# Cross-attention block and RWKV block on eight cores: the scan by halves of the key channels, and norms read from PSUM

## What was changed

- The scan's unit becomes two value channels and half of the key channels (2 x 2 tiles x 100 steps, again 400 elements, again 16 units). Units 0 to 7 need only tiles 0 and 1 of v, k, r and the decay. Each unit has four spread matmuls of 200 columns (before two of 400) and two collect matmuls of 200 columns (before one of 400). The decay is written to two banks, one for each half.
- TensorE's order: the first mixing group and its three products; the decay; tiles 0 and 1 of v and k; then spreads, among which stand the second mixing group and the product for r, tiles 2 and 3 of v, r, tiles 2 and 3 of k, and the gate.
- v's rounded part is written by ScalarE from PSUM and the rest of it by VectorE from PSUM, a half at a time; before, VectorE made both from the copy in SBUF.
- Both layer norms read PSUM: the residual is added by TensorE (a matmul by the identity), the down product is split into two banks of 256 columns, and the SBUF copy of x1 and x2 is made by VectorE behind the scaling. The up product has three banks in place of four.
- ScalarE loads the tanh table behind the shares of the mix, and the sigmoid table behind the squared relu; before, both stood right behind the square root of the norm. VectorE makes all four tiles of `xe`; before, ScalarE made two.
- The gate bias: tiles 0 and 1 go through Wo on TensorE as before, tiles 2 and 3 are added to `y_gated` by VectorE.
- There are fewer matmuls that only keep TensorE busy.

```diff
-        Z = place(RS, KT, T)
+        Z = place(2 * RS, KT // 2, T)
...
+        def pair_of(n):
+            return Z[:, 2 * n:2 * n + 2]
+        def half_of(v, n):
+            h = n // UNITS * (KT // 2)
+            return v[:, h:h + KT // 2]
+        def twice(v):
+            return v.rearrange("p (o m) t -> p o (m t)", o=1).to_broadcast([P, 2, N // 2])
...
-        OUT_BANKS, UP_BANKS, DOWN_BANK = 0, 0, 4
+        OUT_BANKS, UP_BANKS, UP_RING, DOWN_BANKS = 0, 0, 3, (4, 3)
...
-        MIX1_BANK, DEC1_BANK, DEC2_BANK = 0, 7, 0
-        MIXF_BANKS = [2, 3, 4, 5, 1]
-        LERP_ORDER, XF_ORDER = (VAL, W, KEY, REC, GATE), (VAL, W, KEY)
-        PROJ_BANK = {VAL: 1, KEY: 2, REC: 0, GATE: 4}
+        MIX1_BANK, DEC1_BANK, DEC2_BANK = 0, 0, 6
+        MIXF_BANKS = [4, 1, 3, 1, 1]
+        LERP_ORDER, XF_ORDER = (W, VAL, KEY, REC, GATE), (W, VAL, KEY)
+        PROJ_BANK = {VAL: (2, 3), KEY: (4, 3), REC: (0, 0), GATE: (1, 1)}
         VB_BANKS = [5, 6, 2]
-        W_BANK = 7
...
-            keep_warm(3, 7, ident)
+            pe.wait_ge(xb_done, 2)
+            for half, b in enumerate(DOWN_BANKS):
+                pe.matmul(PS[0:T, b, 0:HC], ident[0:T, 0:T], xb_mlp[0:T, half * HC:(half + 1) * HC], start=True, stop=False)
...
             def down_step(k):
                 pe.wait_ge(hid_lo, k + 1)
                 pe.wait_ge(down_lo, k + 1)
-                mm = split_product(PS[0:T, DOWN_BANK, :], [x[:, k, :] for x in hid2], down2[k % RING], k == 0, k == MT - 1)
-                mm.then_inc(down_step_done, 1)
+                for half, b in enumerate(DOWN_BANKS):
+                    mm = split_product(PS[0:T, b, 0:HC], [x[:, k, :] for x in hid2],
+                                       [w[:, half * HC:(half + 1) * HC] for w in down2[k % RING]], False, k == MT - 1)
+                    if k == MT - 1:
+                        mm.then_inc(down_full, 1)
...
+            def spread(n):
+                h, t = n // UNITS, 2 * (n % UNITS)
+                if n == 0:
+                    pe.wait_ge(pick_done, VQ)
+                    pe.wait_ge(v_lo, 1)
+                if n == 1:
+                    pe.wait_ge(dec_exp, KT)
+                if n == 2:
+                    pe.wait_ge(v_kept, 1)
+                if n == UNITS:
+                    pe.wait_ge(v_lo, 2)
+                if n >= len(VB_BANKS):
+                    pe.wait_ge(a_done, n - len(VB_BANKS) + 1)
+                for i in range(2):
+                    for part in (1, 0):
+                        mm = pe.matmul(PS[:, VB_BANKS[n % len(VB_BANKS)], i * (N // 2):(i + 1) * (N // 2)], pick[:, t + i, :],
+                                       flat(v2[part][:, 2 * h:2 * h + 2, :]), start=(part == 1), stop=(part == 0))
+                mm.then_inc(vb_full, 1)
+            def collect(n):
+                h = n // UNITS
+                if n == 0:
+                    pe.wait_ge(k_kept, 2)
+                    pe.wait_ge(ku_done, KT)
+                if n in BY_VECTOR:
+                    pe.wait_ge(p_dve, BY_VECTOR.index(n) + 1)
+                else:
+                    pe.wait_ge(p_pool, BY_POOL.index(n) + 1)
+                for t in (2 * (n % UNITS), 2 * (n % UNITS) + 1):
+                    j, i = t % VQ, t // VQ
+                    pe.matmul(PS[j * DH:(j + 1) * DH, Y_BANK, h * (N // 2):(h + 1) * (N // 2)], gather[:, i, :],
+                              flat(Z[:, h * RS + t, :, :]), start=(i == 0), stop=(i == RS // VQ - 1)).then_inc(y_full, 1)
+            def project_residual():
+                pe.wait_ge(x1_done, 2)
+                pe.wait_ge(g_done, 1)
+                pe.wait_ge(bonus_done, 1)
+                for half, b in enumerate(WO_BANKS):
+                    pe.matmul(PS[0:T, b, 0:HC], ident[0:T, 0:T], x1[0:T, half * HC:(half + 1) * HC], start=True, stop=False)
+            def project_gate_bias(k, half):
+                pe.wait_ge(l1_in["Wo"], 16)
+                pe.wait_ge(gw_done, 2 * k + 2)
+                pe.matmul(PS[0:T, WO_BANKS[half], 0:HC], gate_b[:, k, :], l1_w["Wo"][:, k, half * HC:(half + 1) * HC],
+                          start=False, stop=False)
             mix_first(0)
...
             mix_first(0)
-            mix_first(1)
-            for f in LERP_ORDER[:4]:
+            keep_warm(2, 1, ident)
+            for f in LERP_ORDER[:3]:
                 mix_product(f)
-            pe.wait_ge(mix_tanh, 2)
-            project(VAL, "Wv")
-            pe.wait_ge(l1_in["dec_w1"], 16)
+            pe.wait_ge(l1_in["dec_w"], 32)
             pe.wait_ge(xf_done, XF_ORDER.index(W) + 1)
...
+            project(VAL, "Wv", (0, 1), v_tiles)
             pe.wait_ge(dec_tanh, 1)
...
-            project(KEY, "Wk", (2, 3))
...
+            project(KEY, "Wk", (0, 1), k_tiles)
             spread(0)
             spread(1)
+            mix_first(1)
             spread(2)
+            mix_product(REC)
             spread(3)
+            project(VAL, "Wv", (2,), v_tiles)
             spread(4)
+            project(VAL, "Wv", (3,), v_tiles)
+            spread(5)
+            project(REC, "Wr", (0,), r_tiles)
+            spread(6)
+            project(REC, "Wr", (1,), r_tiles)
+            spread(7)
+            pe.wait_ge(v_kept, 2)
+            project(KEY, "Wk", (2, 3), k_tiles)
+            spread(8)
+            pe.wait_ge(lerp_done, LERP_ORDER.index(REC) + 1)
             mix_product(GATE)
+            spread(9)
+            pe.wait_ge(rk_done, 1)
+            project(REC, "Wr", (2,), r_tiles)
+            project(REC, "Wr", (3,), r_tiles)
+            spread(10)
+            project(GATE, "Wg", (0,), g_tiles)
+            spread(11)
+            project(GATE, "Wg", (1,), g_tiles)
             collect(0)
             collect(1)
+            spread(12)
+            project(GATE, "Wg", (2,), g_tiles)
+            pe.wait_ge(rk_done, 2)
             pe.matmul(PS[:, RK_BANK, 0:N], const("rk_sum"), flat(rk), start=True, stop=True).then_inc(rk_full, 1)
+            spread(13)
+            project(GATE, "Wg", (3,), g_tiles)
+            for n in range(2, 6):
+                collect(n)
+            spread(14)
+            for n in range(6, 8):
+                collect(n)
             spread(15)
+            for n in range(8, 11):
+                collect(n)
+            project_residual()
+            collect(11)
+            project_gate_bias(0, 0)
+            collect(12)
+            project_gate_bias(0, 1)
+            for n in range(13, 2 * UNITS):
+                collect(n)
+            project_gate_bias(1, 0)
...
+            project_gate_bias(1, 1)
...
+            keep_warm(2, 5, ident)
...
-            def layer_norm(n, b, following, mixes):
+            def layer_norm(n, b, mixes):
                 act.wait_ge(ln_var, n + 1)
                 act.activation(rstd[0:T, :], mean_var[0:T, 1:2], ACT.Sqrt, bias=eps[0:T, 1:2]).then_inc(ln_root, 1)
-                load_table(following)
...
-            layer_norm(0, "ln1_b", ACT.Tanh, [("maa_x", xxx_own)])
-            for m in (0, 1):
-                act.wait_ge(xxx_done, 2 * (m + 1))
-                act.activation(xe[:, m, 1:T + 1], PS[:, TURN_BANKS[m], 0:T], ACT.Identity, scale=col("ln1_w", m),
-                               bias=col("ln1_b", m)).then_inc(ln_made, 1)
+            layer_norm(0, "ln1_b", [("maa_x", xxx_own)])
+            load_table(ACT.Tanh)
             act.wait_ge(mixing_set, 4)
-            for part, width in enumerate(MIX_ROWS):
+            def factors(part):
+                width = MIX_ROWS[part]
                 act.wait_ge(mix1_full, part + 1)
-                act.activation(mix_t[part][0:width, :], PS[0:width, MIX1_BANK + part, 0:T], ACT.Tanh).then_inc(mix_tanh, 1)
-            act.wait_ge(down_step_done, MT)
+                act.activation(mix_t[part][0:width, :], PS[0:width, MIX1_BANK, 0:T], ACT.Tanh).then_inc(mix_tanh, 1)
+            def keep(tiles_done, f, kept, h, done):
+                act.wait_ge(tiles_done, 2 * h + 2)
+                act.copy(kept[:, 2 * h:2 * h + 2, :], bank(PROJ_BANK[f][h])[:, 2 * h:2 * h + 2, :]).then_inc(done, 1)
+            def round_values(h):
+                act.wait_ge(v_tiles, 2 * h + 2)
+                act.copy(v2[0][:, 2 * h:2 * h + 2, :], bank(PROJ_BANK[VAL][h])[:, 2 * h:2 * h + 2, :]).then_inc(v_hi, 1)
+            def weigh_keys(h):
+                for m in (2 * h, 2 * h + 1):
+                    act.activation(rk[:, m, :], PS[:, PROJ_BANK[KEY][h], m * T:(m + 1) * T], ACT.Copy,
+                                   scale=col("bonus", m)).then_inc(ku_done, 1)
+            factors(0)
+            act.wait_ge(down_full, 2)
...
             act.wait_ge(dec1_full, 1)
             act.activation(dec_t[0:DEC, :], PS[0:DEC, DEC1_BANK, 0:T], ACT.Tanh).then_inc(dec_tanh, 1)
-            act.wait_ge(proj_full, KT)
-            act.copy(v32, bank(PROJ_BANK[VAL])).then_inc(v_kept, 1)
+            round_values(0)
             act.wait_ge(dec2_full, 1)
             for m in range(KT):
```

(183 more changed lines are left out.)

131 lines of the change are left out of this document (34 added, 97 removed).

## What the kernel has to compute

```python
q = latents @ q_w + q_b                                   # (100, 512)
k, v = split(concat([ctx, latents]) @ kv_w + kv_b)        # (461, 512) each
attn = softmax(where(mask, q @ k.T / 32, -inf)) @ v       # 16 heads of 32
res = attn @ out_w + out_b + latents
x1 = gelu(rmsnorm(res) @ mlp_w1 + mlp_b1) @ mlp_w2 + mlp_b2 + latents   # hidden 2048
```

```python
xa = layernorm(x1, ln1_w, ln1_b)
sx = concat([state[1], xa[:-1]]) - xa
t = tanh((xa + sx * maa_x) @ maa_w1)                      # five groups of 32
xw, xk, xv, xr, xg = (xa + sx * (maa[f] + t[f] @ maa_w2[f]) for f in "wkvrg")
w = exp(-exp(time_decay + tanh(xw @ decay_w1) @ decay_w2))
r, k, v, g = xr @ Wr.T, xk @ Wk.T, xv @ Wv.T, silu(xg @ Wg.T)
for l in range(100):                                      # per head, state s is 16 x 16
    a = outer(k[l], v[l])
    y[l] = r[l] @ (faaaa * a + s)
    s = a + w[l][:, None] * s
y = groupnorm(y) * gn_w + gn_b                            # per head
x2 = x1 + (y * g) @ Wo.T
xc = layernorm(x2, ln2_w, ln2_b); sxc = concat([state[0], xc[:-1]]) - xc
out = x2 + sigmoid((xc + sxc * fmaa_r) @ fWr.T) * (relu((xc + sxc * fmaa_k) @ fWk.T) ** 2 @ fWv.T)
```

## Where the time went without the edit

| | before |
|---|---|
| time, median of 3 (lowest to highest) | 154.63 us (154.09 to 170.62) |
| the profiled execution: its time, its span | 155.38 us, 153.1 us |
| spans of the cores | 149.8 to 153.1 us |
| busy: TensorE, VectorE, ScalarE, GpSimd | 144.5, 100.3, 76.6, 31.6 us |
| granted TensorE clock, mean of each core | 0.997 to 1.000 |
| 84 to 100 us (norm to decay) | TensorE busy nearly throughout |
| 100 to 124 us (scan): TensorE, VectorE, ScalarE, GpSimd busy | 23.0, 21.7, 9.9, 14.7 of 24.0 us |
| 145 to 153 us (end): TensorE busy | 5.1 of 8.0 us |

### Its profile

One profiled execution on the slowest core, in us unless ns is written; L12 is line 12 of the kernel. 1 busy time (PEld: TensorE's weight loads), 2 busy tenths in 40 slices (PEclk: granted clock), 3 DMA queues, 4 the chain that ended last, 5 costly groups with the idle time before them and its releaser, 6 DMA issues.

```text
span 153.1 us, 2785 instructions; the slowest of 8 cores (149.8 to 153.1 us)
## 1 busy us (share of the span) xinstructions
PE 144.5 (94%) x1059; PEld 118.4 (77%) x1059; DVE 100.3 (65%) x247; ACT 76.6 (50%) x194; POOL 31.6 (21%) x53
## 2 busy tenths in 40 slices
PE   7799999999997999999999799999989999999992
PEld 7558879677786789888887699999559356888881
DVE  3439664797696265875766665458999994346813
ACT  3142353674674568977765984170300951009610
POOL 1000000000056000000002003910998779000000
PEclk9999999999999999999999999999999999999999
DMA  3999999999996559999999700000000000000001
GB/s 105 240 325 280 353 359 310 349 330 227 184 301 246 240 164 290 325 327 302 321 334 385 306 6 4 0 2 0 0 4 0 0 0 0 4 0 0 0 0 54
DMA packets 4886, 25.57 MB, mean 167 GB/s; under 512 B 660, under 2 KB 989, under 8 KB 2442
## 3 DMA queue, kind: packets, MB, share of 16 engines
q1 hardware_dynamic: 4870, 25.40, 51.9%
q10 hardware_dynamic: 4, 0.00, 0.0%
HBM read 25.20 MB, written 0.20 MB: 166 GB/s over the span
## 4 chain that ended last, share of the span: by engine, by line
PE 78%; DVE 7%; ACT 4%; POOL 4%; DMA 3%; issue 2%; DVEq 0%; ACTq 0%
PE PS L611 9%; PE PS L554 9%; PE PS L388 7%; PE PS L368 6%; PE PS L370 6%; PE PS L369 6%; POOL arena L1288 3%; DMA arena<-in_v_b 3%; PE PS L459 3%; PE PS L662 3%; PE PS L751 3%; PE PS L671 3%; PE PS L496 3%; PE PS L648 2%; PE PS L594 2%; PE PS L426 2%
## 5 line engine op out<-in xcount | busy, mean ns | idle before, releaser
L554 PEld LDWEIGHTS PS<-arena 128*128 128x128 f32 x128 | 16.3, 191 | 1.7 <-issue 0.4
L1288 POOL TENSOR_TENSOR arena<-arena 128x400 f32<-128x400 f32 x15 | 15.3, 1046 | 10.1 <-ACT arena L935 7.3
L554 PE MATMUL PS<-arena 128*128 128x100 f32 x128 | 16.2, 273 | 0.2 <-DVE arena L1074 0.2
L611 PE MATMUL PS<-arena 128*128 128x100 f32 x128 | 15.9, 275 | 0.3 <-POOL arena L1275 0.3
L611 PEld LDWEIGHTS PS<-arena 128*128 128x128 f32 x128 | 15.5, 191 | 0.7 <-issue 0.6
L375 PE MATMUL PS<-arena 128*128 128x128 f32 x96 | 14.7, 309 | 1.0 <-POOL arena L1240 1.0
L1169 DVE TENSOR_TENSOR_SCAN arena<-PS,arena 128x400 f32<-128x400 f32 x16 | 15.5, 974 | 0.0
L375 PEld LDWEIGHTS PS<-arena 128*128 128x128 f32 x96 | 13.9, 221 | 2.0 <-POOL arena L1240 1.0
L805 ACT ACTIVATE arena<-arena 100x461 f32<-100x461 f32 x16 | 10.7, 673 | 3.8 <-DVE arena L1019 3.8
L1248 POOL TENSOR_TENSOR arena<-arena 100x512 f32<-100x512 f32 x2 | 2.5, 1284 | 42.7 <-DMA arena<-in_mlp_b 42.7
L1087 DVE TENSOR_TENSOR down_w_lo<-arena,down_w_hi 128x512 fp32r<-128x512 f32 x16 | 11.0, 686 | 0.5 <-ACT down_w_hi L860 0.4
(11 more groups left out here) (191 smaller groups left out, 311.9 us busy)
## 6 DMA issues: line engine op xcount, KB each, us to landing
arena<-in_up_w SPq DMA_DIRECT2D x4, 1024.0 KB, 20.4
arena<-in_down_w SPq DMA_DIRECT2D x4, 1024.0 KB, 22.2
arena<-in_hk SPq DMA_DIRECT2D x4, 488.0 KB, 7.1
arena<-in_mix_w SPq DMA_DIRECT2D x1, 1280.0 KB, 8.9
arena<-in_v_w SPq DMA_DIRECT2D x1, 1024.0 KB, 10.7
arena<-in_q_w SPq DMA_DIRECT2D x2, 512.0 KB, 12.5
arena<-in_out_w SPq DMA_DIRECT2D x1, 1024.0 KB, 9.4
arena<-in_Wv SPq DMA_DIRECT2D x1, 1024.0 KB, 12.4
```

Source lines behind the costliest of these rows:

```text
L554: mm = pe.matmul(PS[:, UP_BANKS + j % 4, 0:T], up_w[:, j // UP_TILES, k, (j % UP_TILES) * P:(j % UP_TILES + 1) * P], normed[:, k, :], star ...
L611: mm = pe.matmul(PS[:, PROJ_BANK[f], m * T:(m + 1) * T], l1_w[name][:, k, m * P:(m + 1) * P], xf[f][:, k, :], start=(k == 0), stop=(k == K ...
L1288: pool.tensor_tensor(Z[:, t, :, :], Z[:, t, :, :], r32, ALU.mult).then_inc(p_pool, 1)
```

## A guess before measuring

TensorE and VectorE were taken to share the bound, TensorE limiting the scan after the change; gains of 3.7 + 0.7 + 0.2 + 0.3 = 4.9 us took 154.6 us to 149.7 us, range 146.5 to 152.5 us.

## Measured

Change in run time: +8.4%.

The changed kernel took 167.74 us (median of 4 executions, 167.26 to 167.97); the kernel before, with one more execution beside it, 155.2 us. The ratio is 1.084, 95% interval 1.074 to 1.094: slower by 8%, where I had forecast 3% faster. This number can't be understood without the clocks of the cores: in each of these four executions two or four cores ran at a granted TensorE clock of 0.82 and the others at 1.00, while only one of the kernel before's four executions (170.62 us) lies at such a time.

A forecast was written before the change was run, and what follows sets the result against it.

The forecast's parts named there:

- The scan starts earlier: Ahead of the scan: with projections, mixing and products moved away, VectorE's first multiplication comes near 96.5 us instead of 102.45 us.
- The work only moves into the scan, where TensorE becomes the limit: In the scan: TensorE's list grows about 5.3 us plus perhaps 1.5 us for spreads; VectorE's loop stays near 24 us.
- The 3.7 us: At the scan's end: the gain from ending 3 to 4 us earlier, down product and first norm already included.
- The down product in six matmuls a step for three: In the MLP's down product: six matmuls a step in place of three cost perhaps 0.5 us.
- The norms: At the layer norms: the second loses an add and serial statistics, about 0.7 us; the later table load wins 0.2 us at each.
- Less filler ahead of the group norm's spread: Ahead of the group norm's spread: fewer matmuls that only keep TensorE busy give 0.3 us.
- The rival: In the scan: 64 spreads and 32 gathers of 200 columns cost as much each as 400, adding some 8 us: 158 us.

## Looking back

### Why the prediction was wrong

**The main cause of the measured 8%: the TensorE clock, not the work.** In all four measured executions of the changed kernel two or four of the eight cores had a mean granted clock near 0.82 (0.81 from about 12 us to the end, in the profiled one) and took 165 to 166 us where the others took 146 to 150 us. That is worth 15.6 us of the time: over 20 executions of this kernel the 17 with such low cores have a median of 167.6 us, the three without 152.0 us. The kernel before has the same two levels, 170.5 and 153.7 us, and its median of 155.2 us stood on three executions at full clock and one (170.62 us) that was low. That four of four met the low level here and one of four there is in part the luck of the draw. At equal clocks the changed kernel is the faster one: 167.6 against 170.5 us (0.983), and 152.0 against 153.7 us (0.989, from three executions). Single cores say it more closely: the median span of a core near full clock is 147.3 us against 150.1 us, of a low core 165.6 us against 167.9 us.

**Within an execution, no changed instruction of TensorE calls it down.** The fall comes in the attention's key product, whose instructions are the same in both kernels; the first changed instructions of TensorE run at 51 to 54 us at full clock. With the scan's change alone 3 executions of 6 were low, with the norms' change alone 5 of 6, in the kernel before 19 of 37, in the changed one 17 of 20. The last two shares differ more than chance easily gives, but on the two chips where both ran many times side by side they were 13 of 16 against 14 of 22, which does not settle it. Whether a denser kernel makes the low clock more frequent in the executions that follow stays open. With two thirds of that key product left out, 0 of 6 were low, beside 4 of 11 of the kernel before on that chip: this points to the dense first stage, but chance alone would give it about once in seven, and the pauses and the half clock that came with it (0.50 for 3 to 11 us) were not tried apart. What picks the executions and cores that fall is not shown.

The Trainium skill bears on this, in "TensorE: Matmul & The Clock Gate", section "Seeing it yourself": a peak-current limiter takes a whole die to 13/16 of the clock once three of its cores run dense matmuls, and holds it while the load lasts. The traces agree with the level (0.81) and with its lasting to the end. They differ in its reach: neighbouring cores fell in pairs (0 and 1, or 2 and 3), often one pair alone of the chip, while six cores with the same work stayed at 1.00, and in 18 of 37 executions of the kernel before none fell.

**The failed step: the forecast took the clock for granted.** It gave one sum of durations at full clock, put a change of the clock at nothing without a reason, and named as its only way to slower that small matmuls cost as much as large ones (158 us). The runs showed in its place a second level about 16 us higher, met by both kernels, wider than any effect of the change; a median of three or four executions tells which level was met more often. The times of the kernel before had pointed to it: they ran up to 170.62 us, 10% above the lowest, beside a profile at clock 1.00 throughout.

**At equal clocks, step by step.** On cores at clock 1.00 the forecast was a gain of 4.9 us, measured are 3.0 us over the stages that the change touches, less 0.2 to 1.3 us in the first stage.

- The scan starts earlier: forecast about 6 us, measured 5.1 us (15.12 instead of 20.18 us from the first norm to the first multiplication). Right in kind.
- The work only moves into the scan, where TensorE becomes the limit: right. The scan's loop got 2.4 us longer (24.39 instead of 21.97 us), 1.7 us of it three waits of VectorE for spreads, which came late behind the gate's projection and the gathers; the loop of VectorE also holds r's mixing step (0.55 us) and the second split of v (0.34 us) now. The forecast had y 3.7 us earlier; it was 2.5 us. The 3.7 us was not worked out from its terms: a start 6 us earlier, against 5.3 and 1.5 us more work for TensorE in the scan and 1.9 us less, leaves 1.1 us, and what TensorE's idle time there (1.0 of 24 us before) and its fewer filler matmuls give back was not put in.
- The down product in six matmuls a step for three: forecast 0.5 us more, measured 0.1 us less for the MLP. A miss without weight.
- The norms: forecast 0.9 us at the second and as much at the first. Measured 0.37 us at the second; at the first, with the scan's change in, 0.16 us to the first product and 0.04 us behind it. With the norms' change alone the stretch to the first product was 0.2 us longer, the next one 0.36 us shorter, and y came 0.9 us later. Scaling from PSUM in two halves takes 1.00 us where scaling from SBUF took 0.55 us, and the copies 0.75 us; the later tanh table is still waited for, 0.99 us in the chain of the changed kernel. The term was mis-sized: it priced what left the norm, not the longer scaling and the copies that came in.
- Less filler ahead of the group norm's spread: forecast 0.3 us, measured 0.07 us. The wait was for the square root and the reciprocal (0.78 us), not for the filler.
- The rival, each small spread and gather at the price of a large one (two small for one large): fell. A unit's spread takes 0.45 us for 0.39 us in the chain of waits, and eight gathers of 200 columns take 0.82 us there, where five of 400 took 1.46 us.

### What to carry to other kernels

Before summing durations, look at the whole range of the times before: here a gap of 10% between executions was two levels of the clock, and a change worth 2% can only be judged level with level, by the granted clock of each core. Moving work from ahead of a loop into it gains only until the engine that takes it up becomes the limit; count that engine's work over the loop first (here 4.5 us won ahead of the scan, 2.4 us given back in it). Reading the norm's input from PSUM saved the add of 0.69 us here and paid in the later passes over it (1.00 us for 0.55 us in the scaling, 0.75 us for the copies): the change of the scan alone was as fast as both together.

### What the runs showed of the hardware that was not expected

- Cores fall to 0.81 of the clock in neighbouring pairs, one to four pairs in an execution, at nearly the same time (11.4 to 12.5 us, 13.2 to 13.5 us without the first matmuls), and never came back in the profiled executions. The changed kernel takes about 18 us (12%) longer on them (165.6 against 147.3 us).
- Holding back TensorE's first matmul by 4.5 us held back the fall by about 1.5 us only (the key product itself began 0.8 us later). With a third of the key product and pauses in it, the cores went to 1.2 GHz for 3 to 11 us, and none stayed at 0.81 afterwards.
- A fp32 scaling of 100 x 512 by VectorE took 1.00 us in two halves from PSUM and 0.55 us in one from SBUF.
- In the changed kernel the stretch from the key product to the weighted residual varied by 1.1 us between cores of equal clock (45.4 to 46.5 us); on one of them 0.73 us of it is a pause of TensorE that waits for nothing the profile shows. The kernel before had 45.2 to 45.3 us on six of its cores, 45.6 and 46.3 us on the others. The residual's two matmuls account for 0.2 us between the kernels; what brings the spread between cores was not tried.
